# A graph and mixture-of-experts block: how GpSimd learns that a gathered tile is free

**Trace summary.** One profiled execution on the slowest core, in us unless ns is written; L12 is line 12 of the kernel. 1 busy time (PEld: TensorE's weight loads), 2 busy tenths in 40 slices (PEclk: granted clock), 3 DMA queues, 4 the chain that ended last, 5 costly groups with the idle time before them and its releaser, 6 DMA issues.

```text
span 2433.1 us, 34393 instructions
## 1 busy us (share of the span) xinstructions
PE 1851.1 (76%) x11044; PEld 1449.7 (60%) x11044; DVE 1222.2 (50%) x4533; ACT 685.0 (28%) x1736; POOL 1277.6 (53%) x1310
## 2 busy tenths in 40 slices
PE   0578877878748787787887787877778777777888
PEld 0355555666526665666666666666666666666677
DVE  8322222442235555455555555555555555555576
ACT  6333333332202222222222222222222222222233
POOL 1655565464655654655555555655555555545510
PEclk9899999998868988988989998988998989988999
DMA  7445554443642332322332332332332322322310
GB/s 256 140 147 158 161 158 142 121 118 106 183 120 79 98 94 66 100 77 85 98 89 80 90 94 83 94 89 76 91 92 84 90 85 85 90 81 84 92 42 13
DMA packets 144715, 251.14 MB, mean 103 GB/s; under 512 B 28046, under 2 KB 96062, under 8 KB 144542
## 3 DMA queue, kind: packets, MB, share of 16 engines
q0 software_dynamic: 62352, 170.35, 24.6%
q1 hardware_dynamic: 82190, 78.59, 10.1%
HBM read 216.74 MB, written 32.09 MB: 102 GB/s over the span
## 4 chain that ended last, share of the span: by engine, by line
PE 47%; another core or an unknown queue 22%; DVE 11%; issue 11%; ACT 8%; DMA 1%; SPq 1%; POOL 0%; DVEq 0%; POOLq 0%; ACTq 0%
PE ps_hidden L867 9%; PE ps_expert L878 9%; PE ps_zone L653 3%; PE ps_zone L655 3%; PE ps_proj L832 3%; PE ps_proj L805 2%; PE ps_proj L835 2%; ACT sb_stage L1039 2%; PE ps_zone L697 2%; PE ps_turned L662 2%; PE ps_zone L699 2%; PE ps_hidden L761 2%; PE ps_proj L761 2%; PE ps_expert L687 1%
## 5 line engine op out<-in xcount | busy, mean ns | idle before, releaser
L609 POOL DMA_INDIRECT sb_ring<-xn_table,sb_idx x1299 | 1270.1, 978 | 1050.4 <-PE ps_zone L655 485.3
L878 PE MATMUL ps_expert<-sb_arena,sb_stage 128*128 128x256 f32 x1568 | 444.7, 408 | 61.4 <-DVE sb_arena L1531 34.0
L1039 ACT ACTIVATE sb_stage<-ps_hidden,sb_b_col 128x128 f32<-128x128 f32 x784 | 241.7, 365 | 874.3 <-remote 469.1
L867 PE MATMUL ps_hidden<-sb_arena 128*128 128x128 f32 x3136 | 458.5, 293 | 27.7 <-ACT sb_stage L1039 21.0
L867 PEld LDWEIGHTS ps_hidden<-sb_arena 128*128 128x128 f32 x3136 | 415.8, 206 | 64.6 <-issue 30.7
L1531 DVE SCALAR_TENSOR_TENSOR sb_arena<-ps_expert,sb_small,sb_arena 128x256 f32<-128x256 f32 x392 | 189.0, 482 | 337.1 <-remote 211.6
L653 PE MATMUL ps_zone<-sb_ring,sb_onehot 128*128 128x256 f16 x1299 | 336.6, 287 | 22.6 <-issue 12.4
L878 PEld LDWEIGHTS ps_expert<-sb_arena,sb_stage 128*128 128x128 f32 x1568 | 287.4, 204 | 99.5 <-issue 58.3
L655 PE MATMUL ps_zone<-sb_ring,sb_onehot 128*128 128x257 f16 x1299 | 337.1, 288 | 6.2 <-issue 6.2
L655 PEld LDWEIGHTS ps_zone<-sb_ring,sb_onehot 128*128 128x128 f16 x1299 | 133.5, 103 | 62.6 <-issue 19.3
L653 PEld LDWEIGHTS ps_zone<-sb_ring,sb_onehot 128*128 128x128 f16 x1299 | 134.6, 104 | 51.5 <-issue 14.5
(11 more groups left out here) (175 smaller groups left out, 2267.8 us busy)
## 6 DMA issues: line engine op xcount, KB each, us to landing
sb_ring<-xn_table,sb_idx POOLq DMA_INDIRECT x1299
keys_values<-sb_stage SPq DMA_DIRECT2D x49, 256.0 KB
sb_stage<-keys_values SPq DMA_DIRECT2D x96, 128.0 KB
sb_sums<-x SPq DMA_DIRECT2D x7, 896.0 KB, 11.1
sb_stage<-x SPq DMA_DIRECT2D x49, 128.0 KB
xn_transposed<-sb_stage SPq DMA_DIRECT2D x49, 128.0 KB
sb_arena<-xn_transposed SPq DMA_DIRECT2D x49, 128.0 KB
sb_arena<-x SPq DMA_DIRECT2D x49, 128.0 KB
```

Of the source, the lines that this page charges most:

```text
L609: pool.indirect_dma_start(ring3[:, place, 0:2 * D], None, table, bass.IndirectOffsetOnAxis(tile_idx, 0)).then_inc(signal, 16)
L867: mm = pe.matmul(hidden[e % 2][:, j * P:(j + 1) * P], w1_sb[:, e, c, j * P:(j + 1) * P], halves(tokens_t[b % 2])[:, c, :], start=c == 0, s ...
L878: mm = pe.matmul(expert[e % 2][:, 0:D], halves(act_h[e % len(act_h)])[:, c, :], w2_sb[:, e, c, :], start=c == 0, stop=c == KC - 1, skip_gr ...
L1039: ins = act.activation(halves(act_h[e % len(act_h)])[:, j, :], hidden[e % 2][:, j * P:(j + 1) * P], ACT.Gelu, bias=b1_col[:, e * KC + j:e ...
```

**Old kernel.**

| what | value |
|---|---|
| time, median of 3 runs | 1843.61 us (1839.23 to 1846.73) |
| span of the profiled execution | 2433.1 us |
| mean granted TensorE clock | 0.908 |
| PE busy | 1851.1 us (76%), 11044 matmuls |
| POOL busy | 1277.6 us (53%), 1310 instructions |
| DVE busy | 1222.2 us (50%), 4533 instructions |
| ACT busy | 685.0 us (28%), 1736 instructions |

**Reference program.**

```python
neigh_sum = segment_sum(xn[src], dst)                 # 200,000 gathered rows
neigh_mean = neigh_sum / max(deg, 1)
g = relu(concat([xn, neigh_mean]) @ W + b);  g = g / max(norm(g), 1e-12)
m = layernorm(linear_attention(xn, Wqkv) @ Wout) * gamma   # 8 heads, softmax over q and over k
x = x + g + m
t = layernorm(x)
x = x + t + sum over the top 2 of 8 experts of weight * (gelu(t @ w1[e] + b1[e]) @ w2[e] + b2[e])
```

**Patch.**

`tiles_used` becomes `groups_used`. A group is a run of gathered tiles that ends where a call of `sum_tiles` ends or where a zone ends (4 tiles in the first pass, 3 or fewer in the second, 2 or 3 or fewer in the main stage). TensorE updates the semaphore with the last matmul of a group. GpSimd waits ahead of the gather whose slot was the first of a group, and not before gather 24. VectorE and ScalarE wait for the group of the tile that they waited for.

```diff
-GATHERS_PER_WAIT = 8
+TILE_CALLS = [u.tiles for u in UNITS] + HEAD0_PARTS + [tiles for _, _, tiles in STEPS]
+GROUP_LASTS = sorted({t[-1] for t in TILE_CALLS if len(t)} | set(range(ZONE_TILES - 1, GATHER_TILES, ZONE_TILES)))
+GROUP_OF_TILE = [n for n, (a, b) in enumerate(zip([-1] + GROUP_LASTS, GROUP_LASTS)) for _ in range(b - a)]
+def groups_through(tile):
+    return GROUP_OF_TILE[tile] + 1
...
             for j in range(GATHER_TILES):
-                if j % GATHERS_PER_WAIT == 0:
-                    pool.wait_ge(tiles_used, j + GATHERS_PER_WAIT)
+                if j >= RING and (j == RING or groups_through(j - RING) > groups_through(j - RING - 1)):
+                    pool.wait_ge(groups_used, groups_through(j - RING))
                     stand_alone(pool, passed)
...
-            pe.sem_inc(tiles_used, RING)
...
-                    pe.matmul(zone_bank(z)[:, 0:D + 1], oh, rows[:, D:2 * D + 1], start=False, stop=last,
-                              skip_group_check=True).then_inc(tiles_used, 1)
+                    mm = pe.matmul(zone_bank(z)[:, 0:D + 1], oh, rows[:, D:2 * D + 1], start=False, stop=last,
+                                   skip_group_check=True)
+                    if j in GROUP_LASTS:
+                        mm.then_inc(groups_used, 1)
...
-                    act.wait_ge(tiles_used, min((z + 1) * ZONE_TILES, GATHER_TILES) + RING)
+                    act.wait_ge(groups_used, groups_through(min((z + 1) * ZONE_TILES, GATHER_TILES) - 1))
...
-                dve.wait_ge(tiles_used, j + tiles + RING - OH_RING)
+                if j + tiles > OH_RING:
+                    dve.wait_ge(groups_used, groups_through(j + tiles - OH_RING - 1))
```

More of the change, by code:

```diff
@@ L170 @@
 assert STEPS[-1][2].stop == GATHER_TILES
+TILE_CALLS = [u.tiles for u in UNITS] + HEAD0_PARTS + [tiles for _, _, tiles in STEPS]
+GROUP_LASTS = sorted({t[-1] for t in TILE_CALLS if len(t)} | set(range(ZONE_TILES - 1, GATHER_TILES, ZONE_TILES)))
+GROUP_OF_TILE = [n for n, (a, b) in enumerate(zip([-1] + GROUP_LASTS, GROUP_LASTS)) for _ in range(b - a)]
+assert len(GROUP_OF_TILE) == GATHER_TILES
+def groups_through(tile):
+    return GROUP_OF_TILE[tile] + 1
 def dense_uses(pieces):
@@ L422, in gps_kernel @@
         landed = [sem(f"gather_landed{r}") for r in range(RING)]
-        tiles_used = sem("tiles_used")
+        groups_used = sem("groups_used")
         onehot_made = sem("onehot_made")
```

**Predicted.** The prediction took GpSimd to set the end: 70 us start and tail + 1,624 us of gathers + 495 waits x 0.5 us = 1,942 us. It forecast 1,940 us, range 1,815 to 2,160.

**Effect.** The kernel needs nearly the same time, 0.3% less.

| | before | changed |
|---|---|---|
| median of 20 runs | 1841.3 us (1838.37 to 1846.73) | 1836.82 us (1831.7 to 1841.72) |
| ratio | 1 | 0.997, 95% interval 0.9961 to 0.9979 |
| profiled execution: span, its own time | 1846.1, 1849.04 us (second profile) | 1839.3, 1841.72 us |
| mean granted TensorE clock in it | 0.982 | 0.982 |

The change makes the kernel faster by 0.3%, 4.5 us. That is clear of noise and small; 1940 us and a slowdown had been forecast.

A forecast was written before the change was run, and what follows sets the result against it.

The forecast's parts named there:

- the price of a wait: At GpSimd's waits ahead of gathers: each of about 495 satisfied waits with its stand-alone increment costs 0.5 us.
- a gap of 2.67 us: Ahead of the gather at 1508.72 in GpSimd's timeline: free to start, it still came 2.67 us after its predecessor, not 0.30.
- a span 32% above the median: In the profile used: the span is stretched, as TensorE's busy 1,851.1 us exceeds the measured time.
- first batches that passed their waits without a gap: At GpSimd's first waits: gap only 0.30 us, first long one at the 33rd gather, so perhaps not the wait's.
- half of the bound: For GpSimd's waits: 149 us over 158 batches bounds each at 0.94 us; about half, 0.5 us, was taken.
- a pitch of 1.25 us: GpSimd's 1,299 gathers: 978 ns busy and 0.30 us until the next, at least 1,624 us in all.
- start and tail together at 70 us: Ahead of and behind GpSimd's gathers: some 70 us, leaving GpSimd at most 150 us to spare.
- earlier release: At the ring's slots: gathers start up to seven tiles earlier, worth little as a full ring lies 16 to 24 ahead.
- the strongest way to the other side: Gap not the wait's, GpSimd hidden, earlier release and fewer updates smooth supply: 1,815 us; faster by over 0.5% given 0.21.
- GpSimd is near its limit: GpSimd's gathers: at least 1,624 us of a measured 1,843.61, with at most 150 us to spare.
- Fewer updates of TensorE: At the zone matmuls: the update goes from about 800 of 1,299, worth nothing as neighbours start 0.11 us apart either way.
- Both engines are close to the limit: Whole kernel: TensorE's busy 1,851.1 us and GpSimd's at least 1,624 us of gathers put both near the measured 1,843.61.

**Why the prediction of a slowdown was wrong.**

**What happened.** The change makes the kernel 0.3% faster (1841.3 to 1836.82 us) because GpSimd, at full rate through the whole main stage, is held up less ahead of it. While TensorE stalls, GpSimd fills the ring and stops. With waits for eight free slots it stopped up to seven gathers early; with a wait for each freed group it fills the ring nearly to the last slot. In the profiles GpSimd's idle time beyond its usual gap of 0.3 us fell from 29.3 to 17.7 and 13.4 us, and its last gather started 9 and 15 us earlier, with 87 to 89 us behind it in each kernel. These differences are larger than the gain of 4.5 us because the profiled execution of the kernel before was 6 us slower than its median; two other kernels with waits for eight slots idled 22.1 and 23.2 us. The finer waits alone, with an update of TensorE for every tile, gave a time ratio of 0.9959 to the kernel before; the rarer updates alone gave 1.0005.

**The step that failed: the price of a wait.** The forecast put 0.5 us on each of 495 waits and their stand-alone increments, and got 1,942 us from it. The price of a wait that is already satisfied is zero within what can be measured. A wait ahead of every one of 1,299 gathers gave 0.9957; four more increments ahead of each gather, 5,196 in all, gave 1.0006, and the mean pitch of the gathers behind 640 us stayed 1.26 us. Perfetto Trace Analysis in the Trainium skill, section "DMA Instruction — SWDGE (GPSIMD)", says that the sequencer pushes an instruction into a wait queue and then goes on to decode the next, while the cores generate descriptors. The trace agrees as far as it goes: most gathers last 0.95 us with a gap of 0.30 us, whether nothing, a satisfied wait or four increments stand between them. What the sequencer does during a gather it doesn't show. Where no gather was left to hide them, behind a real wait, the four increments took 0.31 us.

**Where the false price came from.** It was read from a gap of 2.67 us behind a wait that had long been satisfied. That row was of an execution that was stretched as a whole: span 2433.1 us, where the same program run again had 1846.1 us and there a satisfied wait leaves 0.30 us, ahead of the very same gather too. The forecast saw the warning twice (a span 32% above the median, and first batches that passed their waits without a gap) and named both, but then bounded the price by the measured time (0.94 us) and took half of the bound. A bound says what a cost can't exceed; it isn't evidence that there is a cost. The idle time ahead of gathers in the stretched profile adds up to 599.9 us beyond the usual gap, twenty times the 29.3 us of the undisturbed one. Most of it had nothing to do with satisfied waits: 453 us stand ahead of 91 batches whose last slot TensorE, slowed as well, freed only after the gather ahead of them had ended, and 142 us ahead of the 69 others, the one of 2.67 us among them. What stretched that execution was not found; none of the 13 later profiles shows it, neither that of the same program nor those with 1,299 updates or 1,299 waits.

**Two terms that made room for it.** The forecast took "978 ns busy and 0.30 us" as a pitch of 1.25 us and 1,624 us for all gathers. The sum of the two is 1.28 us, and without its idle time the kernel before, run again, took 1,663 us from its first gather to its last. And it put start and tail together at 70 us, where the first gather starts at 66.8 us and 86.6 us follow the start of the last (66.9 and 102.1 us in its own, stretched profile). So 29 us were left in the undisturbed profile, not 149: over the 158 batches that is a bound of 0.2 us, not 0.94. With start, pitch and tail as its own trace has them, the sum would have ruled the price of 0.5 us out.

**The step that was mis-sized: earlier release.** The forecast called it little, because a full ring already lies 16 to 24 tiles ahead of TensorE. True on average, and the wrong question: it matters how far GpSimd is ahead when a stall begins. At the change from the first pass to the second TensorE took no gathered tile for 12.5 us, and GpSimd's stop there was 14.64 us before and 4.26 us in the changed kernel. The dose shows it: in ratios to the kernel before, waits for 16 slots gave 1.0088, for eight 1, for one 0.9957, and finer waits in a ring of 18 slots 1.0002. The forecast did name this as the strongest way to the other side, with 1,815 us; the size was 5 us instead of 26, as GpSimd had only 29 us of idle time to win back at all.

**What was right.** GpSimd is near its limit: the forecast said at most 150 us to spare, and 29 us holds within that, though the 150 came of the two terms above. Fewer updates of TensorE are worth nothing, as said (1.0005). Both engines are close to the limit, as said too, but not for the reason given: TensorE's busy time of 1851.1 us is 1661.4 us in the undisturbed profile of the same work. What shows that they are level are two runs: without one of the two zone matmuls of each tile, some 139 us, the changed kernel took 1825.95 us, and without a quarter of the gathers 1820.9 us. The Trainium skill says in Perfetto Trace Analysis, "Identifying the Most-Contended Engine", that the matmul busy share is not a good measure of how close a kernel is to the roofline (the peak rate), because pipelined matmuls look smaller in the trace. The trace agrees that they overlap: zone matmuls with a mean of 277 ns start 0.11 us apart.

**What to carry to other kernels.**

A satisfied wait and a stand-alone increment between two indirect DMAs that GpSimd issues back to back cost nothing here, so let the producer wait in the smallest unit in which slots come free: waiting for n slots at once throws away up to n - 1 slots of the ring exactly when the consumer stalls. When a profile's span is far above the measured times, profile the same program again before any of its gaps is priced; and before a bound is used, check it against a full sum of start, gathers and tail. When two engines are level and one ends the kernel from a last item with a fixed tail behind it, look at the tail: spreading the same gathers over 7 more steps brought 16 us, over three times what the change did.

**What the runs showed of the hardware that was not expected.**

- An execution of an unchanged program on one core can be 32% longer in its profile (2433.1 against 1846.1 us), with gaps of 0.4 to 16.6 us (the median 2.8 us) ahead of 153 of 160 batches of GpSimd and a granted TensorE clock of 0.908 instead of 0.982. The gaps look like a cost of the instructions at which they stand.
- GpSimd issued gathers of 128 rows at a mean pitch of 1.26 us behind 640 us, in every one of the twelve undisturbed profiles with all gathers, with up to four more semaphore instructions ahead of each. Ahead of 640 us the mean pitch, less idle time, was 1.32 to 1.34 us: 21 to 30 gathers took over 1.5 us there and none later. Why isn't known.
- When a waiting GpSimd is released, the gather starts about 0.8 us after the end of the matmul that frees the slot (370.96 to 371.75 us, 365.7 to 366.49 us), against 0.30 us behind another gather, and 1.10 us with four more increments between wait and gather: a real wait has a price, a satisfied one doesn't.
